# A state space stage with its channels on partitions and two heads a step

**Trace summary.** How to read it: one execution, slowest core, us unless ns; L and a number is a source line. 1 busy time by engine, 2 the same in 40 slices (tenths; PEclk the granted TensorE clock), 3 DMA queues, 4 the chain that set the end, 5 groups by cost and what they waited for, 6 DMA issues and landing times. The chain is left out here.

```text
span 1655.9 us, 24447 instructions
## 1 busy us (share of the span) xinstructions
PE 1385.2 (84%) x8795; PEld 1028.6 (62%) x8795; DVE 1001.3 (60%) x1639; ACT 715.5 (43%) x1396; POOL 619.8 (37%) x549
## 2 busy tenths in 40 slices
PE   4887568799588447988678999999999949999997
PEld 3663445654278334443556777777777638888886
DVE  4762655457855458784666877787787553433343
ACT  2553203255322324666254554654555524444441
POOL 4110110000244251110656666656665325555552
PEclk8999779889899577899799999999999969999998
DMA  2000210200000010000200000000000013333331
GB/s 66 1 1 17 58 41 1 100 1 1 0 0 0 1 35 2 2 2 2 73 12 12 22 14 20 20 14 20 20 14 14 7 42 122 110 110 110 111 111 48
DMA packets 27744, 56.08 MB, mean 34 GB/s; under 512 B 5656, under 2 KB 15192, under 8 KB 27331
## 3 DMA queue, kind: packets, MB, share of 16 engines
q1 hardware_dynamic: 27650, 54.84, 10.2%
HBM read 53.52 MB, written 1.22 MB: 33 GB/s over the span
## 5 line engine op out<-in xcount | busy, mean ns | idle before, releaser
L2367 DVE TENSOR_TENSOR e_act<-e_gated,ps 128x512 f32<-128x512 f32 x66 | 45.4, 688 | 164.5 <-POOL e_gated L2217 164.5
L1660 POOL TENSOR_TENSOR a_raw<-a_prod 128x512 f32<-128x512 f32 x72 | 95.1, 1321 | 83.5 <-DVE a_prod L2053 82.8
L1968 ACT ACTIVATE a_o_high<-a_o 128x512 fp32r<-128x512 f32 x64 | 40.4, 631 | 184.0 <-DVE a_o L2084 184.0
L2050 DVE TENSOR_TENSOR a_prod<-ps,a_rot 128x512 f32<-128x512 f32 x72 | 49.8, 692 | 101.6 <-PE ps L1721 101.5
L1665 POOL TENSOR_TENSOR a_q_low<-a_raw,a_q_high 128x512 fp32r<-128x512 f32 x64 | 82.9, 1295 | 61.5 <-ACT a_q_high L1934 61.5
L2217 POOL TENSOR_TENSOR e_gated<-e_gate,e_wb 128x512 f32<-128x512 f32 x66 | 85.1, 1291 | 55.6 <-ACT e_gate L2300 44.1
L1669 POOL TENSOR_TENSOR a_o_low<-a_o,a_o_high 128x512 fp32r<-128x512 f32 x64 | 82.7, 1293 | 57.1 <-ACT a_o_high L1968 54.7
L1942 ACT ACTIVATE a_shift<-ident,a_nmax 128x128 bf16<-128x128 f32 x256 | 81.9, 391 | 41.3 <-DVE a_nmax L2062 41.3
L2208 POOL TENSOR_TENSOR e_we_low<-e_we,e_we_high 128x768 fp32r<-128x768 f32 x33 | 60.8, 1842 | 93.1 <-ACT e_we_high L2305 93.1
L575 DVE TENSOR_REDUCE x_nmax<-ps 128x2 bf16<-128x512 f32 x128 | 82.6, 690 | 11.2 <-PE ps L349 10.8
L1462 DVE SCALAR_TENSOR_TENSOR m_acc<-ps,m_conv_w,m_acc 128x1020 f32<-128x1020 f32 (+2 forms) x60 | 76.2, 1276 | 20.9 <-ACT m_acc L1407 19.5
(11 more groups left out here) (436 smaller groups left out, 4307.4 us busy)
## 6 DMA issues: line engine op xcount, KB each, us to landing
e_wb<-token_weights SPq DMA_DIRECT2D x33, 512.0 KB, 4.2
e_we<-in_experts SPq DMA_DIRECT2D x33, 384.0 KB, 3.0
a_wq<-in_a_wq SPq DMA_DIRECT2D x16, 256.0 KB, 3.1
a_wo<-in_a_wo SPq DMA_DIRECT2D x16, 256.0 KB, 2.8
m_win<-in_m_winT SPq DMA_DIRECT2D x1, 3080.0 KB
nf_pickU<-in_nf_pickU SPq DMA_DIRECT2D x2, 768.0 KB
nf_raw<-in_ffn_w SPq DMA_DIRECT2D x3, 352.0 KB
x<-in_x SPq DMA_DIRECT2D x1, 1024.0 KB
```

What stands on the lines that cost most here:

```text
L1660: e.tensor_tensor(raw[:, i % 2, :], prod[:, i % 2, 0, :], prod[:, i % 2, 1, :], ALU.add).then_inc(s_raw, 1)
```

**Starting point.**

| | before |
|---|---|
| time, median of 3 runs | 1650.36 us (1648.56 to 1655.1) |
| time of the profiled execution | 1657.75 us |
| its span in the profile | 1655.9 us |
| TensorE busy | 1385.2 us (84%) |
| VectorE busy | 1001.3 us (60%) |
| ScalarE busy | 715.5 us (43%) |
| GpSimd busy | 619.8 us (37%) |

**Reference program.**

```python
x = x + _L1_attn_ref(_layernorm(x), ...)          # one of six residual blocks

def _L1_attn_ref(hidden_states, W_in, conv_w, conv_b, A, D, dt_bias, norm_weight, W_out):
    zxbcdt = einsum('bld,ed->ble', hidden_states, W_in)      # z 512, x 512, B 1024, C 1024, dt 8
    ...
    xbc = silu(sum(conv_w[:, k] * xpad[:, k:k + L] for k in range(4)) + conv_b)
    dt = softplus(dt + dt_bias)
    x_dt, A_dt = x * dt[..., None], dt * A
    # in chunks of 32; over the whole sequence it is, for l >= s,
    #   y[l] = sum_s (C[l] . B[s]) * exp(sum of A_dt over s+1..l) * x_dt[s]
    ...
    y = (Y_diag + Y_off) + D[None, None, :, None] * x
    y = y * silu(z)
    yg = y.reshape(B, L, 8, 64)
    yg = yg * rsqrt(mean(yg * yg, -1) + EPS)
    y = norm_weight * yg.reshape(B, L, 512)
    return einsum('ble,de->bld', y, W_out)
```

**Patch.**

- Loads: the weights come in five pieces (x, dt, B, z, C), the x channels first. The input norm works in two halves of four tiles.
- z is made with channels on partitions, as four more tiles among the channel tiles. The dt product comes after the second tile and its steps are spread over later ones. x is turned to tokens at channels 8 to 11 and scaled by dt right from PSUM.
- Recurrence: 16 steps, each a sequence and a pair of heads. GpSimd multiplies the 0/1 triangle by A_dt, split into a high and a low part; TensorE multiplies those by 0/1 matrices in the one-pass format float32r, and adds the causal mask by a bf16 product. The growth of earlier blocks enters as the bias of ScalarE's exponential. Outputs have channels on partitions.
- The sums of squares, the inverse roots, their spread to channels and the output product of a sequence are made in the steps of the next one.
- The loop over sequences is unrolled.

```diff
-            for dst, src in LOADS:
-                e.dma_start(dst[:], d[src]).then_inc(s_w, 16)
+            e.dma_start(win[:, :, X0:B0], d["m1_winT"][:, :, X0:B0]).then_inc(s_wx, 16)
+            e.dma_start(win[:, :, DT0:], d["m1_winT"][:, :, DT0:]).then_inc(s_wx, 16)
+            e.dma_start(win[:, :, B0:C0], d["m1_winT"][:, :, B0:C0]).then_inc(s_wb, 16)
+            e.dma_start(win[:, :, 0:X0], d["m1_winT"][:, :, 0:X0]).then_inc(s_wz, 16)
+            e.dma_start(win[:, :, C0:DT0], d["m1_winT"][:, :, C0:DT0]).then_inc(s_wc, 16)
...
+    for c in range(CT):
+        ORDER.append(("conv", c))
+        if c in (4, 8, 12, 16):
+            ORDER.append(("z", c // 4 - 1))
...
         @block.gpsimd
+            for n in range(N + 4):                  # N = 16 steps
+                b, q = n // PAIRS, n % PAIRS        # PAIRS = 4
+                if n < N:
+                    if n >= 2:
+                        e.wait_ge(s_seg, n - 1)
+                    for part, a in enumerate((aH, aL)):
+                        of = a[:, 2 * b:2 * b + 2, 2 * q:2 * q + 2, None].bitcast(F32)
+                        ins = e.tensor_tensor(R[:, n % 2, part], tri[:, None, None, 0:P].to_broadcast([P, 2, 2, P]),
+                                              of.to_broadcast([P, 2, 2, P]), ALU.mult)
+                    ins.then_inc(s_R, 1)
+                if n >= 6 and n % PAIRS == 2:
...
+                    e.tensor_tensor(rs[:]..., var[:]..., core.minus_half[:, 0:2 * NHM], ALU.pow).then_inc(s_rs, 1)
...
         @block.tensor
+            for i, (kind, c) in enumerate(ORDER):
+                if i >= 2:
+                    was, of = ORDER[i - 2]
+                    e.wait_ge(*((s_cv, 3 * (of + 1)) if was == "conv" else (s_sz, of + 1)))
...
+                channels(i, 0)
...
+                channels(i, 1).then_inc(s_pj, 1)
...
+            def growths(n):
+                e.wait_ge(s_R, n + 1)
+                if n >= 1:
+                    e.wait_ge(s_grow, 2 * n)
+                e.matmul(a_of[:, :, 0:P], afterR[:], R[:, r, 0, 0], start=True, stop=False, ...)
+                e.matmul(a_of[:, :, 0:P], afterR[:], R[:, r, 1, 0], start=False, stop=False, ...)
+                e.matmul(a_of[:, :, 0:P], mask16[:], two(ident16), start=False, stop=True, ...)
+                e.matmul(a_of[:, :, P:S], ones[:], R[:, r, 0, 1], start=False, stop=False, ...)
+                e.matmul(a_of[:, :, P:S], ones[:], R[:, r, 1, 1], start=False, stop=True, ...)
+                e.matmul(b_of, afterR[:], R[:, r, 0, 1], start=True, stop=False, ...)
+                e.matmul(b_of, afterR[:], R[:, r, 1, 1], start=False, stop=False, ...)
+                e.matmul(b_of, mask16[:], two(ident16), start=False, stop=True, ...).then_inc(s_seg, 1)
+            def products(n):
+                if n >= 1:
+                    e.wait_ge(s_mix, 2 * n)
+                for j in range(2):
+                    h = 2 * q + j
+                    e.matmul(ps[:, CA, j * S:(j + 1) * S], bT[:, h, b * S:b * S + P], cT[:, h, b * S:(b + 1) * S], ...)
+                    mm = e.matmul(ps[:, CB, j * P:(j + 1) * P], bT[:, h, b * S + P:(b + 1) * S],
+                                  cT[:, h, b * S + P:(b + 1) * S], ...)
+                mm.then_inc(s_cb, 1)
+            def outputs(n):
+                e.wait_ge(s_mix, 2 * n + 2)
...
+                for j in range(2):
+                    e.matmul(place(j, slice(0, S)), of(j, 0), mixA[:, n % 2, j, :], start=True, stop=False)
+                for j in range(2):
+                    mm = e.matmul(place(j, slice(P, S)), of(j, 1), mixB[:, n % 2, j, :], start=False, stop=True)
+                mm.then_inc(s_y, 1)
...
+            for n in range(N + 8):
+                if n < N:
+                    growths(n)
...
+                    products(n)
...
+                if 1 <= n <= N:
+                    outputs(n - 1)
+                b = n // PAIRS - 1
+                if 0 <= b < B:
+                    if n % PAIRS == 1:
+                        sums(b)            # 4 products of 256 columns
+                    if n % PAIRS == 2:
+                        turn_sums(b)       # 2 transposes
+                if 0 <= b - 1 < B:
+                    if n % PAIRS == 0:
+                        turn_rms(b - 1)    # 2 transposes
+                        spread(b - 1)      # 4 products of 256 columns
+                    if n % PAIRS == 1:
+                        project(b - 1)     # 8 products of 256 columns
...
         @block.scalar
+            def exps(n):
+                e.wait_ge(s_seg, n + 1)
...
+                e.activation(growA[:, r, :, 0:P], a_of[:, :, 0:P], ACT.Exp)
+                for j in range(2):
+                    ins = e.activation(growA[:, r, j, P:S], a_of[:, j, P:S], ACT.Exp,
+                                       bias=rest[:, b, 2 * q + j:2 * q + j + 1])
+                ins.then_inc(s_grow, 1)
+                e.activation(growB[:, r], ps[:, SB, 0:S]..., ACT.Exp).then_inc(s_grow, 1)
...
         @block.vector
+            for n in range(N + 8):
+                if n < N:
+                    mix(n)                 # growA * CA (512 wide), growB * CB (256 wide)
+                if 1 <= n <= N:
+                    gate(n - 1)            # D * x + y, then times silu(z), 256 wide each
+                b = n // PAIRS - 1
+                if 0 <= b < B and n % PAIRS == 2:
+                    variances(b)
+                if 0 <= b - 1 < B:
+                    if n % PAIRS == 0:
+                        normalise(b - 1)   # 4 operations, 256 wide
+                    if n % PAIRS == 2:
+                        residual(b - 1)
```

More of the change, by code:

```diff
@@ L1212, in stage_mamba_1 @@
     nc, ps = core.nc, core.ps
+    ORDER = []
+    for c in range(CT):
+        ORDER.append(("conv", c))
+        if c in (4, 8, 12, 16):
+            ORDER.append(("z", c // 4 - 1))
+    AT = {what: i for i, what in enumerate(ORDER)}
+    DT_AT, TURN_AT = 1, 8
+    PAIRS = NHM // 2
+    N = B * PAIRS
+    SA, SB, CA, CB, Y, NORM, OUT = 0, 1, 2, 3, 4, 6, 7
     with ExitStack() as ctx:
@@ L1215, in stage_mamba_1 @@
         sem = lambda n: core.sem("m1_" + n)
-        norm = Norm(core, "m1_ln", ctx, core.x, (0, 1))
+        stats, mv = sb("ln_stats", [P, NT, 6]), sb("ln_mv", [P, NT, 2])
+        ve, rstd = sb("ln_ve", [P, NT]), sb("ln_rstd", [P, NT])
+        normed, lnT = sb("normed", [P, 4, D]), sb("ln_T", [P, KD, T])
         win = sb("win", [P, KD, DI + CONV + NHM])
@@ L1228, in stage_mamba_1 @@
+        rest = sb("rest", [P, B, NHM])
         acc = sb("acc", [P, 2, T])
-        xT = sb("xT", [P, 2, T])
+        xT, szT = sb("xT", [P, XT, T]), sb("szT", [P, XT, T])
         bT, cT = sb("bT", [P, NHM, T]), sb("cT", [P, NHM, T])
[L1231 to L1244, removed]
@@ L1251, in stage_mamba_1 @@
[L1251 to L1255, removed]
+        xdt = sb("xdt", [P, NT, DI])
+        R = sb("rows", [P, 2, 2, 2, 2, P], F32R)
+        var, rs = sb("var", [P, 2, NHM]), sb("rms", [P, 2, NHM])
+        turned, rsT = sb("sums", [P, S]), sb("rmsT", [NHM, S])
@@ new lines, in stage_mamba_1 @@
+        sq = acc[:].rearrange("p r (q l) -> p r q l", q=PAIRS)
+        s_small, s_wx, s_wb, s_wc, s_wz = (sem(n) for n in ("small_in", "w_x_in", "w_b_in", "w_c_in", "w_z_in"))
+        s_const, s_late = sem("constants_in"), sem("late_in")
+        s_set, s_round = sem("ident16_set"), sem("constants_rounded")
+        s_st, s_mv, s_ve, s_rstd, s_n, s_tn, s_T = (sem("ln_" + n) for n in (
+            "stats", "moments", "variances", "rstds", "normed", "pair_turned", "pair_T"))
+        s_pj, s_t3, s_cv, s_si, s_sz = (sem(n) for n in ("channels", "first_tap", "taps", "channels_silu", "z_silu"))
@@ L1268, in _ @@
         def _(e):
[L1269 to L1284, removed]
+            for half in range(2):
+                a = slice(4 * half, 4 * half + 4)
+                e.wait_ge(s_mv, 4 * half + 4)
+                e.tensor_scalar(ve[:, a], mv[:, a, 1], LN_EPS, None, ALU.add).then_inc(s_ve, 1)
+                e.wait_ge(s_ve, half + 1)
+                e.tensor_tensor(rstd[:, a], ve[:, a], core.minus_half[:, a], ALU.pow).then_inc(s_rstd, 1)
@@ L1286, in _, with turn @@
         @block.tensor
         def _(e):
[L1288 to L1292, removed]
+            def turn(pair):
+                e.wait_ge(s_n, 2 * pair + 2)
+                if pair >= 2:
+                    e.wait_ge(s_T, pair - 1)
+                bank = ps[:, 5 + pair % 2, :].rearrange("p (k t) -> p k t", k=KD)
+                for j in range(2):
+                    for k in range(KD):
+                        mm = e.transpose(bank[:, k, j * P:(j + 1) * P], normed[:, 2 * (pair % 2) + j, k * P:(k + 1) * P],
+                                         core.ident[:])
+                mm.then_inc(s_tn, 1)
@@ L1293, in _, with channels @@
+            def channels(i, half):
+                kind, c = ORDER[i]
+                at = (c if kind == "z" else XT + c) * P
                 for k in range(KD):
```

(210 more changed lines are left out.)

292 lines of the change are left out of this document (102 added, 190 removed).

**Estimate beforehand.** Three stretches of the stage lie on the path: front (18 us saved), convolution (100 us), recurrence bound by TensorE (96 us, 4 to start, 14 to drain). The stage ends 44 us earlier: 1606 us, between 1582 and 1632 us.

**Effect.** The edit saved 1.1% of the run time.

| | before | after |
|---|---|---|
| time, median | 1651.22 us (4 runs) | 1632.28 us (1627.96 to 1638.29, 4 runs) |
| ratio to before | 1 | 0.9886, 95% interval 0.9864 to 0.9908 |
| span of the profiled execution | 1655.9 us | 1629.9 us |
| the stage, from its first statistics to those of the next stage | 314.84 to 586.90: 272.1 us | 318.01 to 569.39: 251.4 us |
| stage start to first taps | 31.6 us | 16.3 us |

The stage is 20.7 us shorter in the two profiled executions: 15.3 us at the front and 12.0 us in the recurrence are won, 6.6 us in the convolution lost. The medians differ by 18.9 us. The spans differ by 26.0 us, because in these two executions the stages ahead took 3.2 us more and those behind 8.5 us less (1069.0 to 1060.5 us), which the change does not touch; differences are read inside the stage from here on.

A forecast was written before the change was run, and what follows sets the result against it.

The forecast's parts named there:

- a pair costs 6 us: Recurrence, norm and output product: each of 16 pairs of heads costs TensorE 6 us, 96 us in all; VectorE and ScalarE stay below.
- 14 us to drain: End of the stage, after the 16 pairs: 14 us to drain, beside 4 us to start; the stage ends near 542 us.
- the norm's share of 2: Recurrence: a quarter of a sequence's norm and projection, some 2 us of TensorE's 6 us for each pair of heads.
- that loop stays at about 4.5 us a channel, perhaps 10 us for z and the tables: Convolution: 4.5 us a channel, perhaps 10 us for four z products and two ScalarE table switches; 100 us expected.
- the first product waits for the one 3 MB load: Front: VectorE stands 18 us until the first product, which waits for all weights; loading x first saves 18 us.
- The way to a slower kernel: TensorE's clock falls to half while waiting at hand-overs; a pair then costs 11 us, time 1680 us; slower 0.05.

**Why the prediction was wrong in size and right in direction.**

The kernel became 1.1% faster (1651.22 to 1632.28 us), where 1606 us, 2.7% faster, had been forecast with a range up to 1632. In the stage 20.7 us were won and 44 expected. Three terms of the forecast's sum were too low: the first taps of the convolution came 16.3 us after the stage's start and not 13 (3 us), the convolution took 110.4 us and not 100 (10 us), and recurrence, norm and output product took 123.7 us and not 114 (10 us).

**Main cause of the outcome.** The new front (15.3 us, mostly the dt product taken off it) and the new recurrence (12.0 us net) win, and the convolution loses 6.6 us. The recurrence lost 24 us of its own gain to the order of GpSimd's queue. One of its steps is a pair of heads of one sequence, and for each step GpSimd multiplies a 0/1 triangle by the decay exponents of its tokens, into rows that TensorE's first products read. GpSimd makes these rows ahead of TensorE, but the inverse roots of a finished sequence stood between the rows of two steps: GpSimd was idle for 8.4 to 16.2 us until the variances came, worked 2.90 us on the roots, and TensorE then waited 5.9 us for the next rows, three times (17.6 us), and came back partly at its lower clock level (mean 0.62 to 0.69 of 2.4 GHz in those steps). With nothing but the roots issued two steps later, the three long steps fell from 10.9 to 11.7 us to 3.4 us each at a clock of 1.00, and the kernel took 1603.42 us instead of 1632.28. The Trainium skill, "TensorE: Matmul & The Clock Gate", section "Architectural detail: the array is 16× 32×32, not 1× 128×128", says that GpSimd takes its work first in, first out ("GPSIMD is per-Q7 strict FIFO"); the trace agrees, for the rows began at 475.42 us, as the 2.90 us of roots from 472.56 us ended.

**The recurrence, "a pair costs 6 us", "14 us to drain".** The step that failed is the sum by TensorE's busy time alone. It found VectorE and ScalarE below TensorE and left GpSimd out, at nothing, and GpSimd's queue holds the waits. That 6 us a pair came out all the same is luck: the fifteen steps from the first pair's product on VectorE to the last pair's took 89.6 us, 5.97 us each, as a mean of ordinary steps of some 3.3 us, steps of 6.0 to 7.5 us with a norm's products, and three of 10.9 to 11.7 us. With the roots later the same fifteen took 68.0 us, 4.5 us each. An ordinary step took 3.27 us and not 4 (6 less the norm's share of 2) mainly because the outputs of its two heads took 0.80 us and not 1.4; its growth products (1.06 us) and C times B (1.41 us) cost about what the forecast had. The terms that were over their price are the two ends. The start took 6.1 us and not 4, with TensorE waiting for constants that ScalarE rounds. From the last pair's product on VectorE to the last residual sum it took 28.0 us, where the forecast has 20 (6 for that pair and 14 to drain): two sequences' norms and projections still stood there, at a mean clock of 0.67. So 135.7 us became 123.7 and not 114; with the roots later that stretch took 99.7 us.

**The convolution, "that loop stays at about 4.5 us a channel, perhaps 10 us for z and the tables".** Its sum of 100 us was missed by 10 us, and the term that was too small is the one for z. A whole z tile takes its turn in the two pairs of banks, so the channel behind it cannot begin before VectorE has ended the taps of the channel ahead; its eight passes (3.7 us) and its first tap (1.2 us) are then waited out. VectorE stood 3.8 to 5.0 us behind each of the four z tiles, and 4.3 us behind the dt product: together 23 us, some 20 us more than the usual gaps there, where the forecast had 10. With z made in eight half tiles in a bank of its own the convolution took 100.6 us instead of 110.4 and the kernel 1622.12 us. With that and the later roots together it took 1594.79 us.

**The front, "the first product waits for the one 3 MB load".** The size was nearly right (15.3 us of 18), and that was luck, for the reason was not: the load was given the 18 us, and the dt product, which is also taken off the front, was called small. The row used showed VectorE idle for 18 us until ScalarE's result; what TensorE did in that time was not read. TensorE's rows there, in the kernel before, from the dt product to the first channel:

```profile
327.02 1.02 PE L1294 MATMUL ps<-m_win,m_ln_nT 128*128 128x8 f32 x4 [2.18 <-DMA m_win<-in_m_winT]
...
338.81 9.77 PE L1315 MATMUL ps<-m_ln_nT,m_win 128*128 128x512 f32 x16
```

TensorE waited only 2.18 us for the load; then came 11.8 us of dt products (327.02 to 338.81 us). Moving only the dt product behind the second channel of the old kernel brought the first taps 12.5 us forward and the kernel to 1646.15 us from 1651.41. Putting the one load back into the new kernel set the first taps back by 4.6 us, and the time did not show it (1632.60 us).

**The way to a slower kernel, "the clock falls to half at the hand-overs".** It happened in part. The clock was 1.00 in the first six steps, with hand-overs in each; its mean fell in the three steps with a long wait, in the two steps behind the first of these (0.81 and 0.79) and in the drain (0.67). Only the three steps with the long wait came to the 11 us that the forecast puts on every pair in this case. Its 1680 us is also some 6 us below its own sum: sixteen pairs at 11 us instead of 6 add 80 us to 1606.

**What to carry to other kernels.**

Where an engine makes inputs one step ahead for another, look at every other instruction in its queue and ask what that one waits for: a 2.9 us operation that waits for the consumer's own last step turned a lead into a stall of 5.9 us here. Put such work behind the inputs of the step in which its result is needed, not where its own input becomes ready. An idle time tells who ended it, not what the releaser did meanwhile: follow the releaser back (here to TensorE's dt products) before the saving is put down to a load. And a tile that joins the rotation of two buffers costs more than its busy time, because its neighbours can no longer overlap: here VectorE stood 3.8 to 5.0 us behind each. In a buffer of its own and in half tiles the same work cost 0.7 us a piece.

**What the runs showed of the hardware.**

- GpSimd's power to -0.5 goes by columns: 1.04 us for 128x4, 1.67 us for 128x8, 2.90 us for 128x16 and 10.55 us for 128x64, some 0.16 us a column by the profile, while the 128x512 product that makes the rows took it 1.04 us.
- The dt product's cost hung on where it stood: 11.8 us at the front of the old kernel, with a bias product in each of its eight tiles and a clock of 0.61 in the stretch from 310 to 345 us; 8.1 us behind the second channel of the same kernel; 3.6 us in the new one without the bias products.
- TensorE's clock stayed at 1.00 through steps of 3.3 us with waits of well under a microsecond, and its mean fell to 0.63 in a step with one wait of 5.9 us. It also fell without a long wait: with the roots later, a step of 8.61 us in which TensorE stood idle for 0.46 us had a mean of 0.67.
- The float32 outputs of two heads, 64 channels each, took together hardly longer than one product of full width: four passes of 256 columns in 0.48 us (456.78 to 457.26 us), where two passes of 256 columns with 128 channels took 0.44 us (455.37 to 455.81 us).
